# VectorE's order towards the first maximum and first shift, and the low parts of the probabilities as the last products of a unit's values

**Trace summary.** The page is one execution under the profiler, slowest core; times in us unless marked ns, Lnnn a source line. Parts: engine busy times, 40 slices in busy tenths (PEclk is TensorE's granted clock), DMA queues, the critical chain, the costliest instruction groups (busy, mean ns, idle before and its releaser), DMA issues.

```text
span 706.8 us, 11437 instructions
## 1 busy us (share of the span) xinstructions
PE 694.7 (98%) x4062; PEld 604.4 (86%) x4062; DVE 507.3 (72%) x961; ACT 341.4 (48%) x636; POOL 342.2 (48%) x334
## 2 busy tenths in 40 slices
PE   6989999999999999999999999999999999999998
PEld 5768888888888888888888888888989999999998
DVE  5996766767686688778778787777888554574745
ACT  3666353444443444443434434434466955565552
POOL 3858485745747365762748457474675400000000
PEclk9999999999999999999999999999999999999999
DMA  8101111120112102111111201122032722222111
GB/s 272 33 27 34 53 34 30 34 91 19 31 48 76 46 20 75 34 45 45 45 51 34 90 19 46 33 75 76 16 119 90 269 90 90 75 91 75 61 45 46
DMA packets 32073, 45.70 MB, mean 65 GB/s; under 512 B 3984, under 2 KB 17040, under 8 KB 32016
## 3 DMA queue, kind: packets, MB, share of 16 engines
q1 hardware_dynamic: 32016, 44.97, 20.0%
HBM read 31.33 MB, written 13.63 MB: 64 GB/s over the span
## 4 chain that ended last, share of the span: by engine, by line
PE 89%; DVE 5%; issue 2%; POOL 2%; ACT 1%; DMA 0%; SPq 0%; DVEq 0%; POOLq 0%
PE attn_ps L643 14%; PE attn_ps L644 13%; PE attn_ps L645 13%; PE score_ps L643 12%; PE score_ps L645 12%; PE score_ps L644 12%; DVE ring L1195 1%; POOL pT_lo L580 1%; PE max_ps L643 1%; PE max_ps L645 1%; PE max_ps L644 1%; PE shift_ps L643 1%; PE shift_ps L645 1%; PE shift_ps L644 1%; PE qr_ps L796 1%
## 5 line engine op out<-in xcount | busy, mean ns | idle before, releaser
L580 POOL TENSOR_TENSOR pT_lo<-ring,pT_hi 128x512 fp32r<-128x512 f32 x163 | 211.5, 1304 | 197.0 <-ACT ring L1004 196.9
L1003 ACT ACTIVATE pT_hi<-ring 128x512 fp32r<-128x512 f32 x169 | 106.2, 628 | 242.4 <-DVE ring L1309 221.8
L1195 DVE SCALAR_TENSOR_TENSOR ring<-edges_sb,score_ps 128x512 f32<-128x512 uint8 x169 | 115.7, 685 | 107.1 <-PE score_ps L645 98.1
L643 PE MATMUL score_ps<-qT_hi,xnT_hi 128*128 128x512 f32 (+1 forms) x470 | 167.8, 357 | 1.0 <-DVE ring L1195 0.5
L645 PE MATMUL score_ps<-qT_hi,xnT_lo 128*128 128x512 f32 (+1 forms) x470 | 166.0, 353 | 0.0
L644 PE MATMUL score_ps<-qT_lo,xnT_hi 128*128 128x512 f32 (+1 forms) x470 | 165.6, 352 | 0.0
L643 PE MATMUL attn_ps<-pT_hi,xn_hi 128*128 128x512 f32 (+1 forms) x364 | 141.9, 390 | 1.7 <-POOL pT_lo L580 1.6
L644 PE MATMUL attn_ps<-pT_lo,xn_hi 128*128 128x512 f32 (+1 forms) x364 | 136.8, 376 | 0.0
L645 PE MATMUL attn_ps<-pT_hi,xn_lo 128*128 128x512 f32 (+1 forms) x364 | 136.6, 375 | 0.0
L1004 ACT ACTIVATE ring<-ring 128x512 f32<-128x512 f32 x169 | 104.0, 615 | 0.0
L643 PEld LDWEIGHTS score_ps<-qT_hi,xnT_hi 128*128 128x128 f32 x470 | 88.3, 188 | 15.0 <-issue 1.6
(11 more groups left out here) (209 smaller groups left out, 1038.2 us busy)
## 6 DMA issues: line engine op xcount, KB each, us to landing
edges_sb<-in_edges SPq DMA_DIRECT2D x26, 256.0 KB, 2.7
xhatT_out<-r_sb SPq DMA_DIRECT2D x26, 256.0 KB, 2.3
edges_sb<-in_edges SPq DMA_DIRECT2D x13, 320.0 KB, 2.9
x<-in_x SPq DMA_DIRECT2D x13, 256.0 KB, 2.8
x_out<-x SPq DMA_DIRECT2D x13, 256.0 KB, 2.0
qT_hi<-xhatT_out SPq DMA_DIRECT2D x13, 256.0 KB, 2.7
qT_lo<-xhatT_out SPq DMA_DIRECT2D x13, 256.0 KB, 3.0
ring<-x_out SPq DMA_DIRECT2D x13, 256.0 KB, 5.2
```

What stands on the lines that cost most here:

```text
L580: g.tensor_tensor(pT_lo[:, h % 3], slot(h), pT_hi[:, h % 3], ALU.subtract).then_inc(probs_split, 1)
L643: pe.matmul(out_ps, lhs[0], rhs[0], start=start, stop=False)
L1003: a.activation(pT_hi[:, h % 3], slot(h), ACT.Exp, scale=1 / TINY).then_inc(exp_hi_out, 1)
L1195: v.scalar_tensor_tensor(out=slot(s), in0=edges_here, scalar=1.0, in1=score_ps[s % 2][:], op0=ALU.subtract, op1=ALU.add).then_inc(masked, 1)
```

**Timings so far.**

| | before |
|---|---|
| median of 3 runs, us | 708.39 (708.24 to 708.78) |
| the profiled execution's own time, us | 708.6 |
| its span, us | 706.8 |
| TensorE matmul busy, us (share) | 694.7 (98%) |
| VectorE busy | 507.3 (72%) |
| ScalarE busy | 341.4 (48%) |
| GpSimd busy | 342.2 (48%) |
| granted TensorE clock, mean | 1.0 |

**Task.**

```python
xn = layernorm(x)
q, k, v = xn @ Wq.T, xn @ Wk.T, xn @ Wv.T
scores = where(adj.T, q @ k.T, -1e30)
attn = where(adj.T, softmax(scores, axis=1), 0)
x = x + attn @ v
hn = layernorm(x)
probs, idx = top_k(softmax(hn @ router_w.T), 2)      # 64 experts, the first 256 tokens of each are kept
h = gelu(hn @ w1.T + b1)
x = x + sum over kept picks of probs * (h @ w2.T + b2)
```

**Patch.** VectorE's program, steps 9 to 18 above all:
- In step 12, the low part of the turned input of pair 7 (`prep_lo`) moves from the head of the step to its end, behind the last maximum of the first half. In step 14, that of pair 8 moves behind the first shift and the mask.
- The low part of the second part of block 1's queries (`query_lo(1, 1)`) moves from step 11 to step 15.
- The first shift (h = 0) stands ahead of the mask of its step.
- The input's statistics stand behind the mask and ahead of the maximum, not at the end of a step.
- Pair 8 is turned in `attn_ps`, pair 9 in `q_ps`, pair 10 in `route_ps`, so that the buffers come free in the new order.

TensorE's program: in units 1 to 11 of each half, and in the very first unit, the products with `pT_hi` of both channel halves come first and wait for `exp_hi_out` alone; then comes the wait for `pT_lo`, and its products are last. The number of matmuls is the same.

```diff
             else:
-                ps = attn_ps[u % 2] if u < 8 else (route_ps, q_ps)[u % 2]
+                ps = attn_ps[u % 2] if u < 9 else (route_ps, q_ps)[u % 2]
...
-                if u in (8, 9):
-                    pe.wait_ge(q_split, parts_of_queries(1))
+                if u in (9, 10):
+                    pe.wait_ge(q_split, parts_of_queries(1) - (1 if u == 9 else 0))
...
+                n = W // len(tiles)
+                if 0 < u < UNITS - 1 or h == 0:
+
+                    chans = [slice(k * P, (k + 1) * P) for k in range(KC)]
+                    probs = [slice(i * n, (i + 1) * n) for i in range(len(tiles))]
+                    pe.wait_ge(exp_hi_out, h + 1)
+                    for k in range(KC):
+                        for i, m in enumerate(tiles):
+                            high = pT_hi[:, h % 3, probs[i]]
+                            pe.matmul(attn_ps[k][:, 0:n], xn_hi[:, m, chans[k]], high, start=(h == 0), stop=False)
+                            pe.matmul(attn_ps[k][:, 0:n], xn_lo[:, m, chans[k]], high, start=False, stop=False)
+                    wait_probs(pe, h)
+                    for k in range(KC):
+                        for i, m in enumerate(tiles):
+                            mm = pe.matmul(attn_ps[k][:, 0:n], xn_hi[:, m, chans[k]], pT_lo[:, h % 3, probs[i]],
+                                           start=False, stop=False)
+                    mm.then_inc(values_done, 1)
+                    return
                 wait_probs(pe, h)
-                n = W // len(tiles)
...
-                if s % 2 == 0 and s >= 2 and 1 + s // 2 < UNITS:
-                    prep_lo(1 + s // 2)
+                pair = 1 + s // 2 if s % 2 == 0 and 2 <= s < TILES - 2 else None
+
+                pair_last = s in (UNITS - 1, SHIFT_AT)
+                if pair and not pair_last:
+                    prep_lo(pair)
...
-                shift_first = u == 0 and b % 2 == 0 or b == HALVES and u in (0, 2)
+                shift_first = u == 0 and b % 2 == 0 or b == HALVES and u in (0, 2) or h == 0
...
-                if s in (9, 11):
-                    query_lo(1, s // 2 - 4)
+                for m in (12 + 2 * s, 13 + 2 * s) if s < 3 else [15 + s]:
+                    if m < TILES:
+                        statistics(m)
+                if s == 9:
+                    query_lo(1, 0)
+                if s == SHIFT_AT:
+                    prep_lo(pair)
+                if s == SHIFT_AT + 1:
+                    query_lo(1, 1)
...
-                for m in (12 + 2 * s, 13 + 2 * s) if s < 3 else [15 + s]:
-                    if m < TILES:
-                        statistics(m)
+                if s == UNITS - 1:
+                    prep_lo(pair)
```

**Predicted.** The prediction took TensorE to bound the kernel, with VectorE setting the pace before 50 us. Gains of 0.9 + 1.33 + 0.3, less some 0.4, gave 2.1 us and a forecast of 706.4 us, range 705.5 to 707.9.

**After the run.** Change in run time: -0.48%.

The kernel takes 705.04 us after the change (704.72 to 705.39, 6 runs) against 708.49 us before (708.24 to 708.93, 6 runs of the same session): a ratio of 0.9952, 95% interval 0.9942 to 0.9962, or 3.4 us less. TensorE's 4062 matmuls and the clock of 1.0 are the same; the span of the profiled execution went from 706.8 to 703.2 us.

The account below looks back on a forecast made before the run.

Parts of the forecast that it names:

- the first maximum: Before 50 us, TensorE waits 0.9 us before it can turn the first maximum; the turn would come 0.9 us earlier.
- the first values: TensorE's gap before the first values, which wait for pT_lo: 1.33 us lost; first value near 48.3 instead of 50.20.
- steady units gain nothing: From about 50 us TensorE issues without a gap, so VectorE or GpSimd gains there move nothing: no gain.
- the early term: Gaps TensorE loses before 50 us shorten the kernel one for one: 2.1 us in all.
- the spread of the maximum: Before 50 us, another 0.3 us gained, by estimate, around the spread of the maximum.
- new collisions: Some 0.4 us taken off the early gain where the denser TensorE meets VectorE again.
- The way to a slower end: New wait between fourth and fifth product, 144 units, 0.03 us each: 4.3 us lost, 710.6 us; chance of slower 0.05.
- waits which are met show no break: Between values and scores, waits already met show no break of 0.03 us, so the slower end got little weight.

**Why the prediction was wrong.**

The prediction was 706.4 us, with a range of 705.5 to 707.9, and faster as the likely outcome; measured were 705.04 us. The direction held, and so did the mechanism of the first maximum and the first values. One step failed, that the steady units gain nothing (1.68 us were missing), and the early term was too large (2.1 us forecast, 1.53 measured). The two errors pull in opposite ways, and the first is the larger.

- **The main cause of the measured outcome**: the low parts of the probabilities (pT_lo) arrived just late for TensorE, in many places besides the first unit, and the change puts four products in front of the wait for them. With the order of the products changed alone the kernel took 706.00 us instead of 708.45, 2.4 of the 3.4 us. Of those, 0.8 us are before 59 us, 1.2 us come from there to the last mask (1.1 of them in ten small breaks, each in the second unit of a half of a block), and 0.5 us are in the last block.
- **The step that failed**: "steady units gain nothing". It was read from TensorE being busy for 100.00 of 100 us, and from a view of the waits that names only 0.4 us of waiting on pT_lo beyond the first unit. Neither shows breaks of 0.1 us. With both parts of the change, but the new products in the first half of the first block alone, the kernel took 707.06 us; putting them back in only the second unit of each later half gave 705.68 us, and the lead over the kernel before grew by 1.19 us between VectorE's twentieth mask (59 us) and its last (524 us), as in the full change. With the last block's 0.49 us, 1.68 us were missing from the sum.
- **Why the busy time hides it**: in this trace a 128x512 matmul is shown with 0.39 us, while the next one starts after 0.23 us, so 0.07 us more between starts leave no gap. By the Trainium skill, Perfetto Trace Analysis, "Summary: the profiler window per engine type", the reported end of a TensorE instruction is an estimate; this trace agrees, with 0.39 us shown and 0.23 us between starts.
- **Why a thing that is ready in time is late**: pT_lo was done at 90.95 us and the product was due at 91.03, yet it started at 91.10, because its weight load (due at 90.80) stood behind the wait, and began at 91.06. In the nine other units like it the load begins 0.05 us behind the end of pT_lo. The Trainium skill, TensorE: Matmul & The Clock Gate, "Step-by-step: what each phase is for", says that the engine pulls weight loads ahead of running matmuls while the matmuls stay in program order; the loads of this trace, one matmul ahead of their products (90.57 us for the score product at 90.80), agree.
- **VectorE's order, the term that was too large**: the sum was 0.9 us at the turn of the maximum, 1.33 at the first values and 0.3 around the spread of the maximum, less 0.4 for new collisions: 2.1 us, with the first value at 48.3 us. It came at 48.40, but 0.36 us of that was a start-up that the change doesn't touch; from the first mask to the twentieth 1.53 us were gained. The turn did lose its wait (0.9 us by the waits; 1.05 by the starts, 41.88 to 43.04 less the 0.11 between transposes), and the first values their 1.33 us. The gain around the spread didn't come: the gap there grew from 0.27 us (44.69 to 45.19 between starts, less 0.23) to 0.75 (43.31 to 44.29). And 0.39 us is new behind the transposes that follow (46.17 to 46.91, less 0.35), where the scores wait for the low part of pair 8, the piece which the change moved behind the first shift. So 1.14 us stand where 0.4 was set: 1.05 + 1.33 + 0.27 - 1.14 is 1.51 us, near the 1.53.
- **Why the spread is late**: it waits for VectorE's `max_cols`, 128x4 elements, which took 1.01 us there (43.22 to 44.23) while GpSimd's `xn_lo` ran from 42.92 to 44.21. In the six traces that instruction takes 0.17 us in the 30 cases that begin with GpSimd idle; in the 48 that begin while GpSimd is in an instruction, it takes 0.38 to 1.15 us and ends 0.02 to 0.03 us behind the end of GpSimd's. So the earlier turn of the maximum met the start of a GpSimd instruction. With 0.17 us it would have ended at 43.39, before TensorE was due; that is an estimate from these rows, as no run moved GpSimd's instruction.
- **VectorE's order alone is worth little**: 707.71 us, 0.7 us faster. The first value starts early, and the next two units then wait for pT_lo. Each part alone gained 0.8 us up to the twentieth mask (the order of the products 0.80, VectorE's order 0.81), and both together 1.53, near the sum.
- **The way to a slower end**, a break at each new wait in the middle of a unit, didn't happen: it is 0.23 us between starts across it. The full change has that wait in 144 units, the kernel with it in the first half and the second units in 24, and the stretch from the twentieth mask to the last gained 1.19 us in both. The reason given for this, that waits which are met show no break, isn't true of all: the pT_lo above was done 0.08 us before its product was due, and 0.14 us were lost.

**What to carry to other kernels.**

When an engine looks 100% busy, measure the distance between starts of equal instructions, or line up a row that two traces share and look where the difference grows: ten breaks of 0.1 us were 1.1 us here, a third of the gain, and no view of waits named them. Operands that come last belong to the last products of a group, even where they seem to be in time; a wait at the head of a group asked for its data one matmul earlier here than the product needed it (90.80 and 91.03 us). And moving work away from in front of a first result shifted the wait to its next consumers, so the two halves of such a change should be timed apart. Before counting on an earlier small instruction of VectorE, look at what GpSimd runs at its new time.

**What was not expected of the hardware.**

- A wait that was met 0.08 us before its matmul was due still cost 0.14 us: the load of the weights starts late, the matmul starts 0.07 us late, and the one after it 0.30 us behind it instead of 0.23. In nine other units the first matmul is on time and the second alone is 0.08 to 0.11 us late. Behind four transposes the first two matmuls start 0.31 to 0.32 us apart in every kernel too, but nothing is lost there: the first starts 0.03 us behind the last transpose instead of 0.11.
- VectorE's `max_cols` instruction, 0.17 us with GpSimd idle, took up to 1.15 us when it began inside an instruction of GpSimd, and ended with it in 48 of 48 cases.
- The order of the products into the two accumulators made no difference to the 0.23 us per 128x512 matmul. Before, three products in a row went into one, then three into the other; after, two into one, two into the other, then one into each. Each product has its own load of weights in both.
- The start of the kernel, the same in all of these runs up to the first mask, took 16.57 to 17.39 us in six traces; TensorE's first wait, for the weights from memory, was 5.1 to 5.7 us. The 0.82 us between the earliest and the latest first mask are a fourth of the gain that was to be explained, and they have to be taken out before two single traces are compared.
